# A ring of four decay tiles, half in PSUM and half in SBUF, for a selective scan

## What was changed

The decays get a ring of four: slots 0 and 1 in a new SBUF tile, slots 2 and 3 in the two PSUM banks. The two decays of an even unit go to SBUF, those of an odd unit to PSUM. Decays are made for the unit two ahead, no longer for the next, and are issued after the products by C of their turn, no longer before. The wait of a decay looks four scans back, no longer two. To make room, three small tiles of the prefix (a mask, a diagonal row and a history) are laid over a tile that the feed-forward layer uses.

```diff
+        da_sb = sb("da_sb", [P, 2, TC])
...
-        pre_mask = sb("pre_mask", [P, GROUPS // NB])
-        diag_row = sb("diag_row", [P, ROWS])
-        pre_hist = sb("pre_hist", [P, NB, HALO])
+        pre_mask = over("pre_mask", [P, GROUPS // NB], "xlo_rest", 0)
+        diag_row = over("diag_row", [P, ROWS], "xlo_rest", 512)
+        pre_hist = over("pre_hist", [P, NB, HALO], "xlo_rest", 1024)
...
+        DECAYS = [da_sb[:, 0, :], da_sb[:, 1, :], DA[0], DA[1]]
...
-                wait(act, scanned, c, SCANS, k - 1)
+                wait(act, scanned, c, SCANS, k + 1 - len(DECAYS))
                 i = 2 * q + j
-                nc.scalar.activation(DA[j][:, :], dt[:, c.par, i, :], ACT.Exp, scale=aneg[:, i, n:n + 1])\
+                nc.scalar.activation(DECAYS[k % len(DECAYS)], dt[:, c.par, i, :], ACT.Exp, scale=aneg[:, i, n:n + 1])\
...
             for j in range(2):
+                decay(first, 0, j)
+            for j in range(2):
                 act.wait_ge(weighed, GROUPS - 4 + 4 * j)
-                decay(first, 0, j)
+                decay(first, 1, j)
...
                     for k in range(2):
-                        if u + 1 < UNITS:
-                            decay(c, u + 1, k)
-                        elif not is_last:
-                            decay(f, 0, k)
                         if u:
                             if u - 1 in by_act(c):
                                 scale_by_c(c, u - 1, k)
                         elif not is_first and UNITS - 1 in BY_ACT:
                             scale_by_c(p, UNITS - 1, k)
+                        if u + 2 < UNITS:
+                            decay(c, u + 2, k)
+                        elif not is_last:
+                            decay(f, u + 2 - UNITS, k)
...
-                nc.vector.tensor_tensor_scan(h[:, H_SLOT[u], j, :], DA[j][:, :], dbu[:, u % 2, j, :],
+                nc.vector.tensor_tensor_scan(h[:, H_SLOT[u], j, :], DECAYS[(2 * u + j) % len(DECAYS)], dbu[:, u % 2, j, :],
```

## What the kernel has to compute

```python
deltaA = jnp.exp(jnp.einsum('bld,dn->bldn', dt, A))
deltaB_u = jnp.einsum('bld,bln,bld->bldn', dt, Bm, x)
def step(h, inp):
    dA_t, dBu_t, c_t = inp
    h = dA_t * h + dBu_t
    y_t = jnp.einsum('bdn,bn->bd', h, c_t)
    return (h, y_t)
```

## Baseline

| what | value |
|---|---|
| time, median of 3 runs | 1463.62 us (1463.54 to 1573.71) |
| the profiled execution's own time | 1464.34 us |
| span of its slowest core | 1462.6 us |
| busy over the span: TensorE, VectorE, ScalarE, GpSimd | 91%, 85%, 71%, 37% |
| stage of the own tokens' scans | about 870 to 1310 us of the span |

### Profiler output for the unedited kernel

The page is one execution under the profiler, slowest core; times in us unless marked ns, Lnnn a source line. Parts: engine busy times, 40 slices in busy tenths (PEclk is TensorE's granted clock), DMA queues, the critical chain, the costliest instruction groups (busy, mean ns, idle before and its releaser), DMA issues.

```text
span 1462.6 us, 22901 instructions; the slowest of 8 cores (1454.8 to 1462.6 us)
## 1 busy us (share of the span) xinstructions
PE 1328.0 (91%) x8556; PEld 731.8 (50%) x8556; DVE 1237.3 (85%) x1242; ACT 1041.4 (71%) x1684; POOL 543.4 (37%) x486
## 2 busy tenths in 40 slices
PE   7889899999999999999989977999879888689997
PEld 3434334444344444444333336676556665567875
DVE  5588979999989999999997878998889888686654
ACT  3567857868678688786786858889888797771221
POOL 3230211202112122021120258787799788670000
PEclk9969989999999999999999988999989999899999
DMA  5311202111112020210100027433245565210101
GB/s 138 87 49 30 73 15 59 44 52 51 37 37 66 23 63 11 59 51 15 30 1 31 1 56 175 101 115 103 73 137 156 152 196 145 58 44 0 58 15 44
DMA packets 53934, 97.00 MB, mean 66 GB/s; under 512 B 6368, under 2 KB 10592, under 8 KB 53824
## 3 DMA queue, kind: packets, MB, share of 16 engines
q1 hardware_dynamic: 53824, 95.54, 23.4%
HBM read 91.26 MB, written 4.26 MB: 65 GB/s over the span
## 4 chain that ended last, share of the span: by engine, by line
PE 46%; DVE 25%; ACT 9%; issue 9%; POOL 8%; DMA 2%; DVEq 0%; SPq 0%; POOLq 0%; ACTq 0%
DVE pre_p L1641 10%; PE psum L2104 8%; PE psum L2118 8%; PE psum L2036 7%; POOL dbu L1039 6%; DVE h L1491 5%; PE psum L2241 4%; PE psum L2267 4%; PE psum L1970 2%; PE psum L2061 2%; PE psum L1860 2%; DVE pre_x L1602 2%; PE psum L1976 2%; ACT pre_p L1267 2%; ACT ch L1103 2%
## 5 line engine op out<-in xcount | busy, mean ns | idle before, releaser
L1641 DVE TENSOR_TENSOR pre_p<-pre_p,psum 128x2048 f32<-128x2048 f32 x192 | 437.3, 2279 | 63.8 <-ACT pre_p L1267 60.7
L1267 ACT ACTIVATE pre_p<-psum 128x1024 f32<-128x1024 f32 x384 | 372.5, 1024 | 110.3 <-PE psum L2104 109.0
L1491 DVE TENSOR_TENSOR_SCAN h<-psum,carry,dbu 128x512 f32<-128x512 f32 x256 | 317.0, 1271 | 49.2 <-ACT psum L1090 30.8
L1039 POOL TENSOR_TENSOR dbu<-dtx,bb 128x1024 f32<-128x1024 f32 x128 | 304.0, 2375 | 2.7 <-DMA bb<-b_rows 2.5
L2104 PE MATMUL psum<-diag_a,pre_r 32*128 32x512 f32 x1536 | 258.4, 663 | 11.4 <-ACT pre_p L1267 7.5
L1970 PE MATMUL psum<-ident,h 128*128 128x128 f32 x1024 | 162.8, 289 | 56.8 <-ACT ch L1103 31.7
L1090 ACT ACTIVATE psum<-dt,aneg 128x512 f32<-128x512 f32 x256 | 179.7, 704 | 45.8 <-DVE h L1491 43.2
L1103 ACT ACTIVATE ch<-psum,ct 128x256 f32<-128x256 f32 x436 | 184.0, 481 | 36.1 <-PE psum L1970 35.8
L2118 PE MATMUL psum<-pre_p,pre_z 128*32 128x256 f32 x3072 | 194.2, 395 | 15.9 <-DVE pre_p L1641 15.9
L2036 PE MATMUL psum<-pre_xt,win 128*128 128x387 f32 x512 | 187.9, 511 | 15.4 <-DMA pre_xt<-x_pre 5.9
L962 POOL TENSOR_TENSOR pre_e<-pre_e,pre_rounded 128x384 f32<-128x384 f32 x64 | 69.2, 1081 | 349.7 <-ACT pre_e L1259 349.7
(11 more groups left out here) (140 smaller groups left out, 1589.7 us busy)
## 6 DMA issues: line engine op xcount, KB each, us to landing
bb<-b_rows SPq DMA_DIRECT2D x128, 256.0 KB, 4.0
win<-w_in SPq DMA_DIRECT2D x96, 256.0 KB, 2.8
piece<-w SPq DMA_DIRECT2D x8, 1024.0 KB, 7.2
raw<-w SPq DMA_DIRECT2D x8, 1024.0 KB, 7.7
pre_xt<-x_pre SPq DMA_DIRECT2D x7, 774.0 KB, 6.7
wout<-w_out SPq DMA_DIRECT2D x8, 256.0 KB, 7.1
xres<-x_tm SPq DMA_DIRECT2D x2, 1024.0 KB, 7.7
x<-xres SPq DMA_DIRECT2D x2, 1024.0 KB, 6.8
```

What stands on the lines that cost most here:

```text
L1039: nc.gpsimd.tensor_tensor(dbu[:, u % 2, :, :], dtx[:, pair(q), :], bb[:, u % BB_RING:u % BB_RING + 1, :].to_broadcast([P, 2, TC]), ALU.mul ...
L1267: nc.scalar.activation(to, ARG_HALF[half], ACT.Exp).then_inc(exp_done, 1)
L1491: nc.vector.tensor_tensor_scan(h[:, H_SLOT[u], j, :], DA[j][:, :], dbu[:, u % 2, j, :], carry[:, c.par, n, i:i + 1], ALU.mult, ALU.add).th ...
L1641: nc.vector.tensor_tensor(weights, weights, dtx_t.unsqueeze(2).broadcast_to([P, 4, NS, ROWS]), ALU.mult)\
```

## On the chip

The edit cost 6.2% of the run time.

The changed kernel takes 1554.94 us (median of 8 runs, 1552.13 to 1555.8), 1.0621 times the kernel before (95% interval 1.0606 to 1.0635). The kernel before took 1461.85 to 1465.58 us in four of its eight runs and, in a slower state, 1497.71 to 1574.52 us in the others, which the ratio leaves out. The profiled execution's slowest core spans 1551.6 us, 89.0 us more than before.

A forecast was written before the change was run, and what follows sets the result against it. The prediction took VectorE and GpSimd, exclusive during SBUF scans, to bound the scans' stage: 1463.6 us plus 88 us of lost overlap plus 15 us with neither working gives about 1565 us, range 1525 to 1600.

The forecast's parts named there:

- The main cause: Own tokens' scans: 128 of 256 scans, given a second SBUF operand, become exclusive with GpSimd; +88 us.
- The sign: Whole kernel: slower, as prefix-scan rows already showed GpSimd standing still; slower by over 2% given 0.91.
- the rival: Own tokens' scans: slow scans block nothing, some 23 us of decay waits go; 1440 us (within 2% 0.05, faster 0.04).
- the shared stretch: Own tokens' stage: 365 us of GpSimd plus 163 us of SBUF scans, without overlap, make 528 us against 440 us.
- the time in which neither works: Own tokens' stage: VectorE and GpSimd hand over unit by unit, leaving an estimated 15 us.
- The gain that was to be given up: VectorE's decay waits before own tokens' scans, 30.1 us: removing them could bring at most 30 us, but they leave the path.

## Review

### Why the prediction was right, with two terms off in opposite directions

**The main cause, as forecast.** The kernel got 6.2% slower because half of the scans now read two streams from SBUF, the decay and dbu, and such a scan and a GpSimd instruction that reads SBUF hold each other up. The number that shows it: with the decays of every other unit put into SBUF and their timing and order left as before, the kernel took 1560.48 us against 1465.91, those scans lasted 2107 ns and the ones from PSUM 1260 ns. With GpSimd's product replaced by a fill that reads nothing, the changed kernel took 1454.61 us and the kernel before 1457.73 us: no loss, with the same scans reading the same tiles.

**The sign could be read before the run.** The trace before held the effect in other instructions: a prefix scan with both operands in SBUF ran its usual 1.01 us while the GpSimd product that began 0.16 us after it took 1.65 us instead of 0.87. The forecast was that the scan of the own tokens would behave like that one, and it did; the rival, that a scan is slow enough to leave GpSimd room, fails on the 2095 ns that a scan from SBUF lasts in the changed kernel. The Trainium skill, "SBUF — State Buffer", section "Who interferes with whom", says that a VectorE instruction with two SBUF inputs contends with a GpSimd instruction that reads SBUF and not with one that only writes it. Both halves agree with the runs: 2095 ns a scan beside the products, 1346 ns beside the fills, and at most 1284 ns where only fills ran beside the scan.

**The size.** The forecast had GpSimd's work of the stage and 128 scans of 1.271 us (163 us) share one stretch without overlap, +88 us, and added 15 us in which neither works. Profiled, the span grew by 89.0 us. GpSimd's busy time of that stage before, 371.4 us, and the 163 us make 534 us. Counted record by record over the 538 us that the stage now lasts, GpSimd or a scan from SBUF is running for 507 us, and neither for 31 us (29 to 32 us on the eight cores). So the shared stretch was put 27 us too long and the time in which neither works 16 us too short. The two errors nearly cancel, and that the 1565 us forecast came within 1% of the 1554.94 us measured is in part luck.

**The shared stretch.** By the records the exclusion is not complete. GpSimd and scans from SBUF show as running at once for 182 us, while the instructions got longer by only some 160 us: VectorE's scans by 104.6 us (264.5 + 157.1 less 317.0), GpSimd's by 55.7 us. In the changed kernel a product for dbu that met a whole scan of some 1.25 us took 3.39 us for 2.35, so 1.04 us more; a scan that began with 1.03 us of a product still to run took 2.11 us, 0.86 us more. About 0.2 us of a held-up instruction went beside the other one in both. That the 160 us are close to the 163 us of the scans is chance: for 80 us the scans from SBUF ran while GpSimd was idle.

**The time in which neither works.** The 15 us were estimated from VectorE's 69 us of other work in the stage, without a working; measured are 31 us. GpSimd's carry copies wait 111.1 us for scans in that stage, and the scans from SBUF fill only 80 us of GpSimd's idle time; in most of the rest a scan from PSUM or other work of VectorE is running.

**The gain that was to be given up.** Waits of the scans on decays were 30.1 us and were said to be off the path afterwards. They fell to 7.3 us, and waits on dbu rose from 13.0 to 27.9 us. With GpSimd's product replaced by the fill in both kernels, they fell from 36.0 to 14.6 us, and the ring's kernel was still not measurably faster than its pair (0.9925 against 0.9931 times the kernel before, with intervals that overlap). The scans, held up by the reads that GpSimd still makes, took 10.5 us more there, so the fill does not show what the ring would be worth with no exclusion at all. One caution came from a miss: the new order alone, decays behind the products by C and only one unit ahead, had been expected to change nothing and took 1.0155 times as long, as the waits on decays grew to 55.7 us. With the look-ahead and the fill the same order cost nothing that could be measured, which suggests that the look-ahead makes it harmless; the look-ahead by itself was not run.

### What to carry to other kernels

Before moving an operand of a VectorE instruction from PSUM to SBUF, count how many of its streams then come from SBUF, and what GpSimd does meanwhile: the price is taken from the two engines' overlap (here the stage grew by 91 us for 163 us of such scans). Look in the trace for instructions of either engine whose longest is far above their median, and see what the other engine was doing. A buffer put there to remove waits should be priced against those waits first: here 30 us were at stake and 91 us were lost.

### What the runs showed of the hardware

- A scan's broadcast operand counts as an SBUF stream here: the prefix scan reads one column of ones over and over, and still held up GpSimd (1.65 us for 0.87).
- The exclusion goes by instruction. Of two SBUF scans in a row, the first held a 0.19 us carry copy to 1.08 us; the copy came in between, and the product behind it waited for the second scan (3.39 us for 2.35). The longest SBUF scan, 3458 ns, began at 1347.73 us, 0.02 us ahead of a product of 2.36 us, and yet waited for nearly all of it: by the records' starts alone it can't be told which of two so close goes first.
- A fill of 128x1024 by GpSimd took 0.951 us against 2.375 us for the product of the same size. Freeing GpSimd of 1.4 us in each of 128 units made the kernel before only 0.7% shorter, so GpSimd's speed was not what set the pace of that stage. In the changed kernel the same fill, without the product's reads, took off 100 us.
- ScalarE's exponential into SBUF took 722 ns in the median, into PSUM 693 ns, both in the changed kernel: the target hardly matters to it.
